# A causal attention and channel-mix block on eight cores: one plan of four stages against eight interleaved streams, ranges of 126 queries and 64x64 tiles of TensorE

## The chip, the cores and the metric

One Trainium2 chip, all eight NeuronCores, each with a program of its own data and no exchange between them. The metric is the device time of the slowest core in microseconds (us). A core has TensorE (PE; its weight loads are shown apart as PEld), VectorE (DVE), ScalarE (ACT), GpSimd (POOL) and SyncE (SP); DMA transfers are issued from the queues of SP, ACT and POOL and share 16 DMA engines.

## The reference

The input `x` has 4096 tokens of 256 channels. All is in float32.

```python
x = x + attention(layernorm(x), wq, wk, wv, wo)     # 16 heads of 16 channels, causal, softmax(q k / 4)
x = x + ffn(layernorm(x), W_r, W_k, W_v, mu_r, mu_k)
# ffn: xr, xk = mu * x + (1 - mu) * x_prev (the token before);
#      sigmoid(xr @ W_r.T) * (square(relu(xk @ W_k.T)) @ W_v.T)
```

Every row of the softmax needs its own maximum subtracted, and a query sees only the keys up to its own position.

## The kernel before

**Division of the work.** A core owns 9 runs of queries: eight runs of 62 tokens and a small one (called mini) of 16, each with the token before it, so 504 + 17 = 521 query columns. Run r sees `RUN_KEYS[r]` keys (624, 1120, ... 4096). Every core computes the keys and values of all 4096 tokens. The sequence is cut into 8 chunks of 512 tokens (`NT`) and 32 key blocks of 128 (`KB`); the 16 heads form 8 pairs and 4 groups g of 4 heads.

**Float16 in parts.** Keys and queries are split into a high and a low float16 half. A head has a column of 64 rows in the tile `keys`: three bands of 16 rows with the halves, 9 rows that carry the causal mask, 2 rows for the row maximum. Two heads e = 0, 1 stand one above the other in 128 partitions; in `queries` the 64 rows of the other head are zero. The bands are put in place by DMA (`put_band`, lines 461 to 469).

**Preparation.** `x` is loaded twice, by tokens (for the variance) and turned (`xT`). TensorE projects `xT` (line 1060, keys and queries; 1071, values). The reciprocal deviation of each token goes from GpSimd to DRAM and comes back as a row copied to 128 partitions (lines 526, 540), DVE multiplies the projection by it (870), ACT makes the high half (709), GpSimd the low one (654), and DMAs place the bands. Queries go to DRAM and back (548, 559).

**Maxima.** For a group g, run r, chunk c and pair, TensorE makes 126 x 512 scores (two heads by 63 queries, line 1089), masks (`masked`, 1027) and DVE takes their maximum (888). After all runs and chunks of a group the maxima are negated, turned and loaded into `queries` (`negmax`, `turn_max`, `m_load`).

**Scores and sums.** For a block of keys, TensorE makes the turned scores, 128 keys by up to 504 queries, one matmul for each head (line 1132), ACT takes the exponential of two heads at once (732) into one of 6 slots of `mixed`, and TensorE multiplies it with the values, 4 heads at a time in four column tiles of 32 (1168). At the end of a group the 504 columns are turned and divided. After the fourth group the output projection and the channel mix run over three tiles of tokens (1201, 1227, 1236, 1216).

**Order.** `make_plan` writes all steps as one list, and each engine walks it, takes its own steps in that order and waits on semaphores. Group 0's maxima come before any score; then group g's scores run beside group g + 1's maxima, laid out by a time that the plan gives each step. Seven PSUM banks serve: four for scores (two heads by two), three as a ring for all else (`own_bank`); the eighth collects the sums.

## Time and profile before

| What | Value |
|---|---|
| Median of 2 runs | 539.94 us (539.11 to 540.78) |
| Profiled execution | 540.76 us, span 538.9 us on the slowest core |
| Spans of the eight cores | 531.5 to 538.9 us, granted clock 0.834 to 0.842 |
| Busy PE / PEld / DVE / ACT / POOL | 399.1 / 193.2 / 254.6 / 205.9 / 50.6 us |
| Moved by DMA | 28051 packets, 24.96 MB; 17893 of them under 512 B |
| Chain that ended last | PE 55%, DMA 17%, SP's queue 10%, issue 8% |

Busy time of an engine is the time in which at least one of its instructions is under way. "Idle before" is the wait ahead of a group, with what ended it. PE's and PEld's times overlap.

### The profile page before, as it was taken

The page shows a single profiled execution, that of the slowest core. Times are in us where ns is not written, and L with a number is a line of the kernel's source. Part 1 is how long each engine was busy: PE and PEld are TensorE (multiplying, and loading weights), DVE is VectorE, ACT ScalarE, POOL GpSimd, SP SyncE. Part 2 cuts the span into 40 slices and gives each one's busy share as a digit, 9 for nine tenths or more (in the row PEclk, how much of TensorE's full clock was granted, in tenths as well). Part 3 has the DMA queues.
Part 4 walks back from the last instruction along what each step waited for, and adds up shares of the span by engine and source line. Part 5 has one row for each costly group of instructions (what it writes and reads, how often), then busy time and mean ns, then how long its engine had stood idle before and what let it go on. Part 6 is the DMA issues. An engine that isn't in the chain of part 4 may idle for free.

```text
span 538.9 us, 7268 instructions; the slowest of 8 cores (531.5 to 538.9 us)
## 1 busy us (share of the span) xinstructions
PE 399.1 (74%) x2517; PEld 193.2 (36%) x2517; DVE 254.6 (47%) x534; ACT 205.9 (38%) x268; POOL 50.6 (9%) x67
## 2 busy tenths in 40 slices
PE   0700047067198129999999999999999999999877
PEld 0300024023053015763334543444533443234555
DVE  5600133072493017616888678886688700010163
ACT  1000012000110002235666656666565687866532
POOL 7300134010240007000000000000000000000010
PEclk9965558557567657887999999999999998999959
DMA  7496999991598968311000000000000000000001
GB/s 214 90 35 31 86 68 191 76 223 11 108 11 157 129 69 155 51 35 45 0 1 1 4 1 2 0 2 1 3 1 1 2 1 2 0 1 2 1 1 40
DMA packets 28051, 24.96 MB, mean 46 GB/s; under 512 B 17893, under 2 KB 21878, under 8 KB 28018
## 3 DMA queue, kind: packets, MB, share of 16 engines
q1 hardware_dynamic: 26210, 22.26, 33.4%
q0 software_dynamic: 832, 2.10, 3.0%
q8 instruction: 23, 0.38, 0.3%
q10 hardware_dynamic: 976, 0.14, 0.2%
q14 instruction: 10, 0.08, 0.1%
HBM read 17.08 MB, written 1.09 MB: 34 GB/s over the span
## 4 chain that ended last, share of the span: by engine, by line
PE 55%; DMA 17%; SPq 10%; issue 8%; DVE 5%; ACT 3%; POOL 1%; ACTq 0%; POOLq 0%; DVEq 0%
PE banks L1089 14%; PE banks L1132 13%; PE ctx_ps L1168 13%; DMA rstd_k<-rstd 6%; DMA rstd_row<-rstd_k 6%; PE banks L1071 4%; PE banks L1027 4%; DMA queries<-q_parts 3%; SPq L468 3%; ACT mixed L732 2%; PE banks L1201 2%; SPq L559 2%; DMA q_parts<-ctx_sb 2%; PE banks L1216 2%; SPq L512 2%
## 5 line engine op out<-in xcount | busy, mean ns | idle before, releaser
L888 DVE TENSOR_REDUCE row_max<-banks 126x1 f32<-126x512 f32 x288 | 183.0, 684 | 64.8 <-PE banks L1027 40.8
L732 ACT ACTIVATE mixed<-banks,pow_out 128x1008 f32<-128x1008 f32 (+5 forms) x188 | 168.4, 936 | 90.6 <-PE banks L1132 69.3
L1089 PE MATMUL banks<-keys,queries 128*126 128x512 f16 (+7 forms) x344 | 117.5, 400 | 59.0 <-DVE mixed L870 21.5
L1132 PE MATMUL banks<-queries,keys 128*128 128x504 f16 (+7 forms) x512 | 100.7, 297 | 3.4 <-ACT mixed L732 2.2
L1089 PEld LDWEIGHTS banks<-keys,queries 128*126 128x126 f16 x344 | 43.9, 142 | 123.0 <-issue 112.2
L1168 PE MATMUL ctx_ps<-mixed,values 128*32 128x504 f32 (+7 forms) x1024 | 83.4, 424 | 0.0
L870 DVE TENSOR_TENSOR mixed<-banks,rstd_row 128x512 f32<-128x512 f32 (+1 forms) x18 | 11.5, 684 | 90.9 <-DMA rstd_row<-rstd_k 57.8
L709 ACT CAST mixed<-mixed 128x1024 f16<-128x1024 f32 x8 | 8.4, 1047 | 116.2 <-DVE mixed L870 115.8
L1132 PEld LDWEIGHTS banks<-queries,keys 128*128 128x128 f16 x512 | 38.7, 99 | 39.4 <-issue 23.7
L1039 PE MATMUL banks<-eye,early 128*128 128x128 f32 x12 | 3.3, 428 | 62.5 <-issue 47.4
L1060 PE MATMUL banks<-shared,wkT 128*128 128x512 f32 x64 | 38.1, 760 | 3.0 <-issue 2.5
L1071 PE MATMUL banks<-wvT,shared 128*128 128x256 f32 x128 | 37.2, 449 | 0.0
L1071 PEld LDWEIGHTS banks<-wvT,shared 128*128 128x128 f32 x128 | 28.4, 226 | 6.3 <-issue 1.4
L1168 PEld LDWEIGHTS ctx_ps<-mixed,values 128*32 128x32 f32 x1024 | 22.3, 109 | 21.8 <-issue 14.8
L700 ACT ACTIVATE values<-banks,rstd 128x256 f32<-128x256 f32 x32 | 13.2, 474 | 43.0 <-PE banks L1071 35.1
L670 POOL MEMSET mixed<- 128x4 f32 x1 | 0.1, 104 | 290.4 <-PE ctx_ps L1168 290.4
L1039 PEld LDWEIGHTS banks<-eye,early 128*128 128x128 f32 x12 | 2.1, 217 | 63.3 <-issue 63.3
L930 DVE RECIPROCAL recip<-banks 126x16 f32<-126x16 f32 (+1 forms) x8 | 1.6, 206 | 48.2 <-PE banks L1177 48.2
L1060 PEld LDWEIGHTS banks<-shared,wkT 128*128 128x128 f32 x64 | 15.3, 247 | 22.9 <-issue 22.9
L654 POOL TENSOR_TENSOR mixed<-mixed 128x1024 f16<-128x1024 f32 x8 | 16.4, 2064 | 72.4 <-ACT mixed L709 72.4
L801 DVE BATCH_NORM_STATS2 bn<-values 128x6 f32<-128x256 f32 x32 | 11.2, 412 | 17.3 <-DMA values<-core_x 17.3
L1027 PE MATMUL banks<-tri,eye_big 62*128 62x63 f16 (+1 forms) x144 | 17.8, 195 | 0.0
(111 smaller groups left out, 217.5 us busy)
## 6 DMA issues: line engine op xcount, KB each, us to landing
values<-core_x SPq DMA_DIRECT2D x8, 512.0 KB, 12.2
shared<-core_xT SPq DMA_DIRECT2D x8, 512.0 KB, 22.0
keys<-mixed SPq DMA_DIRECT2D x24, 128.0 KB, 7.8
rstd_row<-rstd_k SPq DMA_DIRECT2D x3, 512.0 KB, 9.9
keys<-mixed POOLq DMA_DIRECT2D x12, 128.0 KB, 10.8
keys<-core_key_rows SPq DMA_DIRECT2D x6, 256.0 KB, 24.4
keys<-mixed SPq DMA_DIRECT2D x16, 64.0 KB, 7.4
queries<-q_parts SPq DMA_DIRECT2D x6, 126.0 KB, 13.2
```

The lines of the kernel that those rows point to most:

```text
L468: eng.dma_start(keys[first:first + DK, PAIRS // 2 * oc:PAIRS // 2 * (oc + 1), span], source[64 * e:64 * e + 64, part % 2, oc, 0:span.stop ...
L654: nc.gpsimd.tensor_tensor(low, product[:, n % 2, :, 0:w], high, ALU.subtract).then_inc(lo_ready, 1)
L700: last = nc.scalar.activation(dst, bank[:, D * k:D * (k + 1)].rearrange("p (h d) -> p h d", d=DK), ACT.Identity, scale=rstd[:, kb:kb + 1])
L732: nc.scalar.activation(probs[:, s % PSLOTS, :, 0:w], scores[:, 2 * (s % 2):2 * (s % 2) + 2, 0:w], ACT.Exp, scale=pow_out[:, 5:6]).then_inc ...
L870: nc.vector.tensor_tensor(product[:, n % 2, oc, 0:w], bank[:, 0:w], rstd_row[:, part % RSLOTS, first:first + w], ALU.mult)\
L888: nc.vector.reduce_max(row_max[:, g % 2, BANDS * x + r, c:c + 1], bank[0:2 * RC, 0:w], AXX)\
L1027: return nc.tensor.matmul(dst, left, right, start=False, stop=True)
L1060: last = nc.tensor.matmul(bank[:, 0:w], wT[name][:, c, P * oc:P * (oc + 1)], src, start=(c == 0), stop=(c == NC - 1))
L1071: last = nc.tensor.matmul(bank[:, D * k:D * (k + 1)], xT[:, j, c, t0:t0 + P], wT["wv"][:, c], start=(c == 0), stop=(c == NC - 1))
L1089: last = nc.tensor.matmul(dst, queries[:, pair(g, x), r].rearrange("p e q -> p (e q)"), keys[:, pair(g, x), T * c:T * c + w], start=True, ...
L1132: last = nc.tensor.matmul(out[:, e, n * k:n * (k + 1)], keys[:, pair(g, h), P * kb:P * (kb + 1)], queries[:, pair(g, h), i0 - 1:BANDS, e], ...
L1168: last = nc.tensor.matmul(ctx_ps[32 * i:32 * i + 32, MAIN - n:MAIN], values[:, v0:v0 + 32], probs[:, (first + x) % PSLOTS, e, n * k:n * (k ...
```

## The change

- **Plan.** Eight streams (loads, keys, queries, values, maxima, scores, sums, finished tokens) are each in order, and a fixed string of letters, `ORDER`, merges them.
- **Ranges.** The eight runs form 4 ranges R of two runs, 126 queries. A unit of attention is a range and a group, 16 units in all, the short ranges first; a block of scores holds four key blocks of 126 columns (`make_blocks`). Each range's tokens are finished while later ranges compute.
- **64x64 tiles.** Maxima: two heads of the same row half, each on a tile of its own (line 1059), so 128 x 512 scores are two matmuls. Scores: for each key block and pair, four matmuls of 64 keys by 126 queries, two row halves by two column halves (1100). The zero halves of `queries` are gone. The causal mask of the turned scores moves from a matmul to a selection on GpSimd after the exponential (665); maxima keep theirs as matmuls (972).
- **Preparation.** Tokens are scaled by GpSimd (619; the first chunk by DVE and ACT), turned on TensorE (1008, 1003) and copied by ACT; `xT`, the DRAM rows of deviations and the queries' round trip are gone. ACT takes the high half straight from PSUM, DVE the low half (855). Each chunk's bands are placed apart; those of chunks 6 and 7 wait for the maxima ahead of them in the plan.
- **Maxima after DVE.** Splitting them into two float16 parts moves to GpSimd (647 to 654), once per unit.
- **Fillers.** 27 matmuls on `ones` at the start, and 2 + 1 + 9 + 3 matmuls into `ctx_ps`, which nobody reads, in the last tile.

SyncE's queue at the start of the program, before (`values` holds x; `core_` names are DRAM inputs):

```order
L500 DMA shared<-core_xT 128x1024
L498 DMA values<-core_x 128x1024 x2
L522 DMA rstd_q<-rstd 126x4x1
L524 DMA rstd_q<-rstd 17x1
L500 DMA shared<-core_xT 128x1024
L526 DMA rstd_k<-rstd 128x4x1
L540 DMA rstd_row<-rstd_q 128x521
L500 DMA shared<-core_xT 128x1024
L492 DMA early<-core_wv 128x2x256
L526 DMA rstd_k<-rstd 128x8x1
L540 DMA rstd_row<-rstd_k 128x512
L498 DMA values<-core_x 128x1024
```

and now:

```order
L507 DMA early<-core_wv 128x2x256
L517 DMA values<-core_x 128x1024
L523 DMA queries<-core_query_rows 11x4608 x2
L525 DMA keys<-core_key_rows 11x4x1024 x2
L517 DMA values<-core_x 128x1024
L525 DMA keys<-core_key_rows 11x4x1024 x2
L517 DMA values<-core_x 128x1024
L525 DMA keys<-core_key_rows 11x4x1024 x2
L517 DMA values<-core_x 128x1024
L465 DMA keys<-halves 16x4x1024 x8
L525 DMA keys<-core_key_rows 11x4x1024 x2
```

The turned copy and the round trips of the deviations left the queue; the mask rows follow the chunk they belong to.

TensorE in the middle of attention, before (L1089 maxima, L1132 scores, L1168 sums):

```order
L1168 MATMUL ctx_ps<-mixed,values 32x504 x4
L1089 MATMUL banks<-keys,queries 126x512 x3
L1132 MATMUL banks<-queries,keys 128x504 x2
L1089 MATMUL banks<-keys,queries 126x512
L1132 MATMUL banks<-queries,keys 128x504 x2
L1089 MATMUL banks<-keys,queries 126x512
L1168 MATMUL ctx_ps<-mixed,values 32x504 x4
```

and now, in the last range (L1059 maxima, L1100 scores, L1134 sums):

```order
L1059 MATMUL banks<-keys,queries 64x512 x2
L972 MATMUL banks<-eye_big,tri 64x62 x2
L1100 MATMUL banks<-queries,keys 64x126 x16
L1059 MATMUL banks<-keys,queries 64x512 x2
L1134 MATMUL ctx_ps<-probs,values 32x126 x16
L1059 MATMUL banks<-keys,queries 64x512 x2
L1100 MATMUL banks<-queries,keys 64x126 x32
```

Two matmuls of 504 columns became sixteen of 126 on quarter tiles; four sums of 504 columns became sixteen of 126.

TensorE after the last maximum, now (L1200 and L1181 belong to the third tile of tokens):

```order
L1100 MATMUL banks<-queries,keys 64x126 x16
L1181 MATMUL banks<-late,shared 126x256 x2
L1100 MATMUL banks<-queries,keys 64x126 x32
L1134 MATMUL ctx_ps<-probs,values 32x126 x16
L1100 MATMUL banks<-queries,keys 64x126 x16
L1134 MATMUL ctx_ps<-probs,values 32x126 x16
L1100 MATMUL banks<-queries,keys 64x126 x32
L1134 MATMUL ctx_ps<-probs,values 32x126 x16
L1100 MATMUL banks<-queries,keys 64x126 x16
```

Only scores and sums of the last unit and the remains of the tile are left there.

```diff
+FREED_CHUNKS = 3
+PACED_CHUNKS = (6, 7)
...
+HSLOTS = 3
+MAX_SLOTS = 4
+FIRST_ON_DVE, FIRST_ON_ACT = (0, 1), (2, 3)
+WARM_WAVES = 27
...
+def runs_of(R):
+
+    return [2 * R, 2 * R + 1] + ([BANDS] if R == 0 else [])
...
+def make_blocks(R):
+
+    whole, last = SLOT_BLOCKS[2 * R + 1], min(KB, SLOT_BLOCKS[2 * R + 2])
+    blocks, at = [[]], 0
+    for kb in range(last):
+        first = 0 if kb < whole else RC
+        if at + TQ - first > T or kb == whole - 1:
+            blocks.append([])
+            at = 0
+        blocks[-1].append((kb, at, first))
+        at += TQ - first
+    return blocks
...
+def max_steps(R, g):
+
+    whole = [(n, c) for c in range(NT) for n, r in enumerate(runs_of(R)[0:2]) if T * (c + 1) <= RUN_KEYS[r]]
+    return [("max", R, g, n, c, e) for n, c in whole + [(0, "rest")] for e in range(2)]
...
+    keys = [("wstat", "wk"), ("stats", 0), ("rstd", 0), ("wscale", "wk"), ("first_scale",), ("wturn", "wk")] + normal(1)
+    for j in range(NT):
+        keys += turned(j) + (normal(j + 2) if j + 2 < NT else []) + projected(j)
...
+ORDER = (
+    "llllkkllkllklkqlkkllvkkkkqkklvqkklqkkqkkqkkkvkkqkkvkqkkqkvqqqqvvlvqkkkvlkkvvvkmmmmlkmlmkkkkkvmvmkvmv",
+    "mmkmkmmmmkmkmmmvkkvvkkmmkmmvmmvkmmmmkmkkvfmkmmmkkmmmmmmmkkkvmmkmmvmmvvmmsvmssmvsmsmmpvpmsmmpmsmsvmkv",
...
-    plan += part_steps(0) + [("q_store", 0, 0), ("x_load", 4), ("q_store", 1, 0)]
...
+    streams = {letter: iter(steps) for letter, steps in make_streams().items()}
+    return [next(streams[letter]) for letter in "".join(ORDER)]
...
-                        sp.dma_start(rstd_k[T * chunk[0]:T * (chunk[-1] + 1)].rearrange("(k p) -> p k", p=P),
-                                     rstd[:, TB * chunk[0]:TB * (chunk[-1] + 1)],
-                                     allow_slow_non_contiguous=True).then_inc(rstd_stored[part], 16)
-                elif kind == "rstd_load":
...
-                    size = src.shape[0]
-                    sp.dma_start(rstd_row[:, part % RSLOTS, 0:size], src.unsqueeze(0).broadcast_to([P, size]))\
-                        .then_inc(row_loaded[part % RSLOTS], 16)
...
-                    to = (q_parts, q_parts_mini)[mini][n].rearrange("e d a t -> (e d) a t")
-                    for oc in range(2):
-                        sp.dma_start(to[:, PAIRS // 2 * oc:PAIRS // 2 * (oc + 1)],
-                                     (q_hi, q_lo)[n][:, oc, MAIN * mini:Q if mini else MAIN]).then_inc(q_stored[n][mini], 16)
...
+                elif kind == "band" and step[2] < PARTS - 1:
+                    _, which, band, e = step
+                    sp.wait_ge(hi_ready, number["project", which, 1] + 1)
+
+                    sp.wait_ge(max_done, maxima_before[step])
+                    put_band(sp, which, band, False, (e,))
...
-                elif kind == "split":
-                    n, w = number[step], Q if step[1] == "q" else T
-                    pool.wait_ge(hi_ready, n + 1)
-                    free_parts(pool, step[1])
-                    high, low = halves(step[1])
-                    nc.gpsimd.tensor_tensor(low, product[:, n % 2, :, 0:w], high, ALU.subtract).then_inc(lo_ready, 1)
...
+                    for p, i, src in tiles:
+                        last = nc.gpsimd.tensor_scalar(src[0:p], src[0:p], rstd[0:p, i:i + 1], 1.0, ALU.mult, ALU.mult)
+                    last.then_inc(scaled, 1)
...
+                    nc.gpsimd.tensor_scalar(neg_max[:, slot, 1, :, 0:len(runs_of(R))], neg_max[:, slot, 0, :, 0:len(runs_of(R))], 1 / BIG, 1.0, ALU.mult, ALU.mult)\
+                        .then_inc(max_high_ready, 1)
+                    for negated, (high, _) in parts:
+                        last = nc.gpsimd.tensor_scalar(high, negated, 1 / BIG, 1.0, ALU.mult, ALU.mult)
+                    last.then_inc(max_high_ready, 1)
+                    pool.wait_ge(max_high_ready, 2 * (unit(R, g) + 1))
+                    for scaled_max, (high, low) in scaled_parts:
+                        last = nc.gpsimd.tensor_tensor(low, scaled_max, high, ALU.subtract)
+                    last.then_inc(max_parts_ready, 1)
...
+                    for kb, at, first in BLOCKS[R][b]:
+                        for n in range(2):
+                            if kb == own_block(2 * R + n + 1):
+                                at += RC * n - first
+                                own = probs[0:RUN, s % PSLOTS, :, at:at + RC]
+                                nc.gpsimd.affine_select(own, own, [[0, 2], [1, RC]], ALU.is_ge, 0.0, base=-1, channel_multiplier=-1)\
+                                    .then_inc(probs_masked, 1)
...
+                    nc.scalar.copy(xqT[:, c, 0:QM] if which == "q" else xT[:, which, c], bank).then_inc(xT_ready, 1)
...
+                    nc.scalar.copy(dst, bank[:, 0:D].rearrange("p (h d) -> p h d", d=DK)).then_inc(v_ready, 1)
+                elif kind == "project":
+                    _, which, oc = step
+                    act.wait_ge(work_ready, u + 1)
+                    if oc == 0:
+                        free_halves(act, which)
+                    nc.scalar.copy(halves(which)[0][:, oc], bank).then_inc(hi_ready, 1)
...
-                    nc.vector.tensor_tensor(product[:, n % 2, oc, 0:w], bank[:, 0:w],
-                                            rstd_row[:, part % RSLOTS, first:first + w], ALU.mult)\
-                        .then_inc(product_ready, 1)
+                        free_halves(dve, which)
+                    high, low = halves(which)
+                    nc.vector.tensor_tensor(low[:, oc], bank, high[:, oc], ALU.subtract).then_inc(lo_ready, 1)
...
+                        nc.vector.reduce_max(row_max[:, slot, e, n, c:c + 1], bank, AXX).then_inc(max_done, 1)
...
+            def keep_streaming(waves):
+
+                for _ in range(waves):
+                    nc.tensor.matmul(ctx_ps[:, 0:P], eye[:], values[:, 0:P], start=True, stop=True)
...
+            pe.wait_ge(ones_ready, 6)
+            for _ in range(WARM_WAVES):
+                nc.tensor.matmul(ctx_ps[:, 0:P], ones[:], ones[:], start=True, stop=True)
...
+                elif kind == "xturn":
+                    _, which, c = step
+                    if which != 0:
+                        pe.wait_ge(scaled, number["scale", which] + 1)
...
+                        for k in range(TB):
+                            if which == 0 and c == 0:
+                                pe.wait_ge(first_scaled[k], 1)
+                            last = nc.tensor.transpose(bank[:, P * k:P * (k + 1)], x_in[:, which, k, P * c:P * (c + 1)], eye[:])
...
-                    own = P * own_block(r + 1) - T * c
-                    for n, x in enumerate((0, 1) if h == 2 else (h,)):
-                        dst = bank[0:2 * RC, SMALL * n:SMALL * n + w]
-                        last = nc.tensor.matmul(dst, queries[:, pair(g, x), r].rearrange("p e q -> p (e q)"),
-                                                keys[:, pair(g, x), T * c:T * c + w], start=True, stop=not 0 <= own < w)
-                        if 0 <= own < w:
-                            last = masked(dst[:, own:own + RUN], tri[:].rearrange("k e q -> k (e q)"), eye_big[:, 0:RUN])
...
+                    parts, w = remainders(R) if c == "rest" else ([(n, c, 0)], T)
+                    for n, c, at in parts:
+                        r = runs_of(R)[n]
+                        own, size = own_keys(r)
+                        own -= T * c
+                        inside = 0 <= own < w
+                        for x in range(2):
+                            last = nc.tensor.matmul(bank[head_rows(x, 64), at:at + w], queries_of(g, x, e, slice(RS * r, RS * (r + 1))),
+                                                    keys_of(g, x, e, T * c, w), start=True, stop=not inside,
+                                                    tile_position=(64 * e, 64 * x))
+                        if inside:
+                            for x in range(2):
+                                last = masked(bank[head_rows(x, 64), at + own:at + own + size], tri[64 * e:64 * e + RUN],
+                                              eye_big[64 * e:64 * e + RUN, 0:size], (64 * e, 64 * x))
...
-                        kbs, i0, n = BLOCKS[b]
-                        for k, kb in enumerate(kbs):
+                        for kb, at, first in BLOCKS[R][b]:
+                            columns = slice(RS * (2 * R + (first > 0)), RS * (2 * R + 2))
                             for e in range(2):
-                                last = nc.tensor.matmul(out[:, e, n * k:n * (k + 1)],
-                                                        keys[:, pair(g, h), P * kb:P * (kb + 1)],
-                                                        queries[:, pair(g, h), i0 - 1:BANDS, e], start=True,
-                                                        stop=(kb != own_block(i0)))
-                            if kb == own_block(i0):
-                                for e in range(2):
-                                    last = masked(out[:, e, n * k:n * k + RC], eye_big[:], tri[:, 0])
+                                for half in range(2):
+                                    last = nc.tensor.matmul(out[head_rows(half, 64), e, at:at + TQ - first],
+                                                            keys_of(g, h, e, P * kb + 64 * half, 64),
+                                                            by_run(queries_of(g, h, e, columns)), start=True, stop=True,
+                                                            tile_position=(64 * e, 64 * half))
                     last.then_inc(scores_ready, 1)
...
-                            last = nc.tensor.matmul(ctx_ps[32 * i:32 * i + 32, MAIN - n:MAIN], values[:, v0:v0 + 32],
-                                                    probs[:, (first + x) % PSLOTS, e, n * k:n * (k + 1)],
-                                                    start=(kb == 0), stop=(kb == KB - 1), tile_position=(0, 32 * i))
+                            last = nc.tensor.matmul(ctx_ps[32 * i:32 * i + 32, first:TQ], values[:, v0:v0 + 32],
+                                                    probs[:, slots[x], e, at:at + TQ - first], start=(kb == 0),
+                                                    stop=(kb == BLOCKS[R][-1][-1][0]), tile_position=(0, 32 * i))
...
+                    if t == TILES[-1] and g1 == GROUPS:
+                        keep_streaming(2)
...
+                    if t == TILES[-1] and c1 == NC:
+                        keep_streaming(1)
+                elif step == ("attn", TILES[-1]):
+                    attn_half(step, 1).then_inc(work_ready, 1)
+                    keep_streaming(9)
```

## Rows read from the trace of the kernel before

**Rows 1.** The page, forty equal slices of the span: GB/s moved by DMA.

```profile
GB/s 214 90 35 31 86 68 191 76 223 11 108 11 157 129 69 155 51 35 45 0 1 1 4 1 2 0 2 1 3 1 1 2 1 2 0 1 2 1 1 40
```

**Rows 2.** Stretches: span; busy us (count) per engine; PE clock, DMA share, GB/s.

```profile
0.00:110.00 110.00, 27.69 (x78) 15.94 (x78) 26.15 (x84) 9.54 (x14) 26.84 (x35) 0.70 0.93 100
110.00:245.00 135.00, 92.16 (x269) 51.02 (x269) 61.75 (x133) 18.15 (x34) 21.57 (x27) 0.67 0.69 96
245.00:505.00 260.00, 254.75 (x2053) 108.94 (x2057) 151.82 (x273) 168.78 (x197) 0.00 (x0) 0.98 0.01 2
505.00:539.00 34.00, 24.53 (x130) 17.30 (x118) 14.91 (x44) 9.46 (x24) 2.20 (x5) 0.77 0.05 16
```

**Rows 3.** Chain of waits: start us, length us, what.

```profile
19.32 31.33 DMA rstd_k<-rstd
...
94.49 15.57 DMA queries<-q_parts
...
312.44 1.00 PE ctx_ps L1168 x32
...
323.82 0.98 PE ctx_ps L1168 x8
```

**Rows 4.** Groups by shape: busy us, mean ns; idle before and its releaser.

```profile
L888 DVE TENSOR_REDUCE row_max<-banks 126x1 f32<-126x512 f32 x288 | 183.0, 684 | 64.8 <-PE banks L1027 40.8 <-PE banks L1089 23.1
...
L732 ACT ACTIVATE mixed<-banks,pow_out 128x1008 f32<-128x1008 f32 x64 | 68.1, 1101 | 34.6 <-PE banks L1132 27.1 <-PE banks L1027 7.2
L1089 PEld LDWEIGHTS banks<-keys,queries 128*126 128x126 f16 x344 | 43.9, 142 | 123.0 <-issue 112.2
...
L1132 PEld LDWEIGHTS banks<-queries,keys 128*128 128x128 f16 x512 | 38.7, 99 | 39.4 <-issue 23.7
...
L801 DVE BATCH_NORM_STATS2 bn<-values 128x6 f32<-128x256 f32 x32 | 11.2, 412 | 17.3 <-DMA values<-core_x 17.3
...
L870 DVE TENSOR_TENSOR mixed<-banks,rstd_row 128x512 f32<-128x512 f32 x16 | 10.1, 685 | 59.1 <-DMA rstd_row<-rstd_k 57.8 <-PE banks L1060 1.2
```

**Rows 5.** The same grouping without shapes (page, part 5), the scores of line 1132.

```profile
L1132 PE MATMUL banks<-queries,keys 128*128 128x504 f16 (+7 forms) x512 | 100.7, 297 | 3.4 <-ACT mixed L732 2.2
```

**Rows 6.** TensorE in order of time, 331 to 337 us: start, length, instructions.

```profile
331.73 0.24 PE L1027 MATMUL banks<-eye_big,tri 62*126 62x62 f16 x1
331.90 0.56 PE L1132 MATMUL banks<-queries,keys 128*128 128x441 f16 x2
332.39 0.23 PE L1027 MATMUL banks<-tri,eye_big 62*128 62x63 f16 x2
...
335.32 0.65 PE L1089 MATMUL banks<-keys,queries 128*126 128x512 f16 x2
335.80 0.54 PE L1132 MATMUL banks<-queries,keys 128*128 128x441 f16 x2
336.18 0.38 PE L1089 MATMUL banks<-keys,queries 128*126 128x512 f16 x1
```

**Rows 7.** All engines in order of time, the first 28 us.

```profile
7.15 3.85 DVE L843 TENSOR_SCALAR early<-early,wk_mean_var,pow_out 128x256 f32<-128x256 f32 x2
...
11.14 1.09 PE L1039 MATMUL banks<-eye,early 128*128 128x128 f32 x4 [11.14 <-DVE early L843]
...
24.25 3.68 PE L1060 MATMUL banks<-shared,wkT 128*128 128x512 f32 x8
```

**Rows 8.** All engines in order of time, the last 34 us.

```profile
506.30 0.66 PE L1177 MATMUL banks<-eye,ctx_sb 128*126 128x128 f32 x4 [0.70 <-ACT ctx_sb L746]
...
526.76 3.62 PE L1216 MATMUL banks<-rstd_row,shared 128*126 128x256 f32 x16
...
536.38 0.23 SPq L595 DMA_DIRECT2D out_mini<-shared  x1
```

**Rows 9.** DMA issues: count, KB each, median us from issue to landing.

```profile
keys<-mixed SPq DMA_DIRECT2D x24, 128.0 KB, 7.8
...
queries<-max_turned SPq DMA_DIRECT2D x16, 2.0 KB, 1.7
```

1206 lines of the change are left out of this document (547 added, 659 removed).

## The prediction

> **What bounds the kernel now.** I cut the span into stretches first [rows 2]: TensorE is busy for 27.7 of the first 110 us and 92 of the next 135, then for 254.8 of 260 us between 245 and 505, and for 24.5 of the last 34. In the long stretch DVE has 152 us of work and ACT 169: TensorE is the bound there, for 260 us. The first 245 us are bound by preparation. DMA moves 90 GB/s or less in most slices there [rows 1], since much of it is small pieces, though it reaches 214 GB/s in the first slice, and the chain shows what is waited for: 31.3 us until the deviations have reached DRAM, 15.6 us for queries to come back from it [rows 3].
>
> The sum has three parts, the time to the first maximum, the time from there to the last maximum, and the end. It is made against the profiled execution, 538.9 us of span and 1.9 us around it, 540.8 us, 0.9 us above the median of 539.9.
>
> **Part 1, to the first maximum: 45 us.** Before, the first maximum came at 110 us, when the queries had landed (94.49 + 15.57) [rows 3]. The round trips, the turned copy of x and the 126-byte pieces of the queries are gone. What is left on TensorE ahead of the first maximum, by the new plan: 3 weight turns at 1.09 us [rows 7], 10 turned half chunks of four transposes of the same shape, also 1.09 each (0.66 later [rows 8]; the mean granted clock of this stretch is 0.70 [rows 2]), 8 projection steps of four matmuls (1.84 each, half of 3.68 [rows 7]) and 7 value steps of four matmuls of 256 columns (0.9 each by [rows 8], 3.62 / 16 x 4): 3 + 11 + 15 + 6 = 35 us. The first weights turned at 11.1 us, after a DVE scaling that took 3.85 us for two instructions beside a long GpSimd memset [rows 7]; the memset of `queries` is gone, so I start the work at 8 us: 43, and 2 for waits. DMA must bring 8.9 MB by then (seven chunks of x, weights, queries, mask rows, four placements): 42 us at the 214 GB/s of the first slice, 89 us at the 100 GB/s of the first 110 us [rows 1, 2]. Pieces are now 2 KB or more, so I take the first rate; 89 us is the upper end.
>
> **Part 2, from the first to the last maximum.** TensorE's work, at prices of the warm stretch, where one instruction starts after another:
> - *Sums.* Columns stay the same. Four key blocks of 126 columns and four heads took 1.00 us for 32 instructions (0.25 a block), eight of 504 columns 0.98 [rows 3]. Now 68 blocks of 126 and 15 of 63 in each of 4 groups: 272 x 0.25 + 60 x 0.13 = 76 us, as before.
> - *Scores.* 83 key blocks x 4 groups x 2 pairs = 664 quads of four 64x64 matmuls. No row shows tiles in two row halves at once. Lower end: all four stream together, a fourth of 504 columns; two matmuls of 441 take 0.38 us [rows 6], so 126 take 0.055, in all 36 us. Upper end: the old rate for the same columns, 100.7 us [rows 5] over the 604 such pieces of 126 queries, 0.167, in all 111 us. The sums are nearest: there four tiles side by side run one matmul and its weights every 0.031 us (1.00 / 32). With four of one pass and as many weights a quad is then near 0.10: I take 66 us.
> - *Maxima.* 288 units of 512 columns, now two matmuls side by side. One matmul of 512 columns starts 0.24 us after the other (335.32 to 335.80 for two) [rows 6]. If the units of the other row half overlap fully it is 0.12 each, 35 us; without overlap 0.26 with a second weight load, 75 us. DVE frees one bank at a time, so about half can overlap: 0.18, 52 us. 32 remainders and the masks: 5 us.
> - *Drains.* Two matmuls of 441 columns take 0.49 us before a mask of 62 rows and 0.38 before another full one, and the mask itself 0.17 for 62 columns [rows 6]. A change of the array's shape thus costs about 0.1 us. Masks now have the maxima's shape, those of the scores are gone, and 80 sums steps cost two changes each: 16 us.
>
> The sum is 76 + 66 + 52 + 5 + 16 = 215 us. The last unit's scores and sums (8 of 75 block pairs, 17 us) come after the last maximum: 198. The rest in this part: 25 value steps at 0.9, 10 projection steps at 1.84 [rows 7], 8 turns at 0.66 [rows 8], 15 turned maxima at 0.23, four tiles of tokens at some 4.8 (16 matmuls of 256 or 126 columns at 0.23 or less, 8 transposes at 0.16), in all 23 + 18 + 5 + 3 + 19 = 68. Together 266 us; TensorE was busy 98% of the long stretch [rows 2], here two others are nearly full, so 3% are added: 275 us.
>
> DVE in the same part: 288 reductions at 0.635 (183.0 / 288 [rows 4]) = 183, remainders 9, 10 low halves at 0.69 and two chunks of statistics at 2 us [rows 4] = 11, 15 negated maxima 4, four tiles 16: 223 us. ACT: 146 exponentials at 1.05 (1.10 for the 1008 columns of most [rows 4]), copies of values, turned tokens, halves and sums some 35: 188 us. Both are hidden under TensorE's 266; if it turns out cheaper, DVE is late next. GpSimd's new masks and maximum parts are hidden as units run ahead of their scores; the 4 placement DMAs of a unit land in 1.7 us each [rows 9]. The paced placements of chunks 6 and 7 stand in SP's queue before those loads, and wait for maxima that are older in the plan, so I cost them at nothing; without that cover each would hold the scores for a placement, 7.8 us [rows 9].
>
> **Part 3, the end: 41 us.** After the last maximum a chain through DVE, GpSimd, TensorE, ACT and DMA, 5 us; then 18 exponentials at 1.10, 20 us. Last, one tile of 126 tokens: copy, turn, divide, turn back, output projection, statistics, power, two projections and a gate on small pieces; its counterparts are 0.2 to 0.8 us each, some 22 of them, and the last store takes 2.5 us of its own (issue at 536.4, end 538.9 [rows 8]): 16 us. The fillers write a bank that nobody reads and stand where TensorE waits; they cost at most 15 x 0.1 us.
>
> 45 + 275 + 41 + 1.9 = **363 us**, 33% below 540.
>
> **Two rules weighed.** The 128-column weight loads of the scores take 99 ns and the 126-column ones of the maxima 142 [rows 4]. The Trainium skill, "TensorE: Matmul & The Clock Gate", section Weight-path perf modes, says that the fast weight load wants exactly 128 columns, and "TensorEngine Tiling (Array Packing)", Gotcha 2, that column tiling turns it off; the trace agrees with the first. By it the 2656 loads of 64 columns gain nothing from it, and if they stand in line the scores go to the upper end. The same page, Key Properties, says that a change of tiling mode, not of tile, drains the engine; [rows 6] agree with the first half, and no row shows the second.
>
> **The rivals.**
> - *DVE becomes the bound.* Scores at 0.055 and maxima at 0.12 bring TensorE to 266 - 30 - 17 = 219 us, under DVE's 223. Then part 2 is 223 and 3 to 5%, 232: **320 us**. For it: sums run four tiles together. Against: two row halves were never together here, and short matmuls carry their weights.
> - *Tiles share one path for weights.* Scores 0.167, maxima 0.26: 266 + 45 + 23 = 334, with 2% 341: **429 us**. For it: 142 ns for a load of 126 columns. Against: eight loads of 32 columns are hidden in each sum.
> - *Preparation stays bound by DMA.* First maximum at 89 us; later work is less crowded, so of the 44 us some 35 stay: **398 us**. For it: 100 GB/s in the first 110 us. Against: most packets there were under 512 B.
> - *Slower.* A switch between the row halves drains the array as a change of shape does, in each of the 2656 score matmuls and 640 maxima matmuls. At 0.1 us this is 330 us more, **690 us**. It decides from 0.055 us a matmul (3296 x 0.055 = 181, so 544 us). For it: the 62-row mask costs 0.17 us. Against: that is a change of the tile's shape, and sums change column tiles at no visible cost.
> - *The string does not mesh.* A step whose partner is late holds all behind it on every engine, and the new overlap is lost: part 2 is TensorE's 266 plus a fifth, **410 us**.
>
> **How the numbers follow.** The forecast, 335 to 390 us, has 0.50; DVE as the bound 0.15; weights in line 0.13; late DMA 0.08; no meshing 0.09; slower 0.03; 0.02 that several add up to no change. I take the range from 320 to 420: it holds the forecast, the fast rival's value, late DMA, and no meshing, and leaves out most of the weights-in-line case and what lies below 320, some 0.2. A measurement of this kernel tells about 2% (11 us) from no change. Faster by over 2%: 0.95; within: 0.02; slower: 0.03.
>
> **What would show it.** The first maximum at 45 us and no gap at its DMA; TensorE near full from about 80 us to the last maximum; a quad of scores in 0.10 us, a lone unit of maxima in 0.24 and two together in less than 0.48; ACT's exponentials still 1.10 us; DVE's reductions in sum 190 us and their idle time ended by TensorE. Wrong: reductions back to back with TensorE waiting for `max_done` (fast rival); a quad at 0.16 or more; idle TensorE ended by DMA past 60 us; GpSimd named as a releaser of sums, since its masks have no row here; row switches that show as gaps of 0.05 us or more between score matmuls.

## The result, and the profile after

The changed kernel takes 341.53 us in the median of 12 runs (338.83 to 360.3), the kernel before 541.24 us in the median of 10 (538.77 to 557.47). The ratio is 0.6311, with a 95% interval of 0.6285 to 0.6336: 37% faster. In some executions a few cores show a lower granted clock for the first half; this ratio leaves those executions out, and below I compare cores that are not touched by it. The forecast was 363 us, 21 us too high. Of the profiled execution (340.82 us, span 339.0 us) the page says, for its slowest core:

```profile
span 339.0 us, 15506 instructions; the slowest of 8 cores (333.4 to 339.0 us)
...
PE 306.4 (90%) x6776; PEld 211.1 (62%) x6776; DVE 249.6 (74%) x538; ACT 215.5 (64%) x317; POOL 73.0 (22%) x213
...
PE   8769989999979999999999999999998998887995
...
DVE  2687278988667887888788798888997988970022
ACT  1325434335757775777666777888787787888932
...
PEclk9979999999999999999999999999999999999999
...
GB/s 157 287 198 173 132 156 187 88 168 82 51 75 20 4 6 13 8 35 70 36 4 19 5 5 4 4 3 4 19 4 17 7 2 4 4 5 6 15 4 15
...
PE 67%; DVE 9%; DMA 7%; issue 7%; ACT 4%; POOL 2%; SPq 2%; POOLq 0%; ACTq 0%; DVEq 0%
```

The last row is the share of each engine in the chain that ended last. The reader is to see two things. TensorE is at 8 or 9 in nearly all slices from the fourth on, where it was busy for 27.7 of the first 110 us before [rows 2], and DMA moves 132 to 287 GB/s in the second to the sixth slice, which now lie between 8 and 51 us; before, those slices (13 to 81 us) moved 90 or less [rows 1]. And DVE stands at 6 to 9 beside TensorE up to the last maximum, 74% of the span against 90%.

The same execution cut at the prediction's own borders, the first and the last maximum (columns: span, busy us and count per engine, granted clock, DMA share, GB/s):

```profile
0.00:46.81 46.81, 38.17 (x179) 26.51 (x179) 26.74 (x103) 16.40 (x33) 27.71 (x58) 0.96 0.86 185
46.81:301.72 254.91, 239.17 (x5914) 162.29 (x5915) 215.47 (x410) 176.04 (x247) 42.39 (x146) 1.00 0.17 34
301.72:339.00 37.28, 29.05 (x685) 22.28 (x685) 7.39 (x25) 23.03 (x37) 2.85 (x10) 1.00 0.04 10
```

So the parts are 46.8, 254.9 and 37.3 us, where 45, 275 and 41 were forecast. These rows answer to [rows 2]: the granted clock, 0.70 and 0.67 in the first 245 us before, is now 0.96 and up. TensorE is busy for 38.2 of the first 46.8 us, where it stood still for 82 of the first 110. The costliest groups of the page (busy us, mean ns; idle before and its releaser), which answer to [rows 4, 5]:

```profile
L873 DVE TENSOR_REDUCE row_max<-banks 128x1 f32<-128x512 f32 x288 | 181.0, 684 | 27.8 <-PE banks L1059 19.5
L730 ACT ACTIVATE probs<-banks,pow_out 128x1008 f32<-128x1008 f32 (+3 forms) x164 | 162.4, 1034 | 36.0 <-PE banks L1100 33.8
...
L1134 PE MATMUL ctx_ps<-probs,values 128*32 128x126 f32 (+1 forms) x2656 | 84.9, 264 | 5.2 <-issue 4.8
...
L1100 PE MATMUL banks<-queries,keys 59*64 59x126 f16 (+1 forms) x2656 | 68.5, 215 | 5.7 <-ACT probs L730 2.9
...
L1059 PEld LDWEIGHTS banks<-keys,queries 59*64 59x64 f16 x704 | 28.0, 104 | 31.6 <-DVE row_max L873 14.6
```

L873 is the reduction of a maximum, L730 the exponential, L1134 the sums, L1100 the scores, L1059 the maxima. The last row is new: TensorE's weight load for a maximum waits 14.6 us for DVE to have read a bank, while DVE's reductions wait 19.5 us for TensorE. Each waits for the other, which is what two nearly level engines look like.

TensorE in order of time, in the middle of the attention (start us, length us, instructions; lengths overlap the next start, so the price is the distance between starts; `[0.56 <-issue]` is idle time in which the profile shows nothing that was waited for):

```profile
250.14 0.39 PE L1100 MATMUL banks<-queries,keys 59*64 59x126 f16 x14
250.33 0.40 PE L1059 MATMUL banks<-keys,queries 59*64 59x512 f16 x2
250.43 0.33 PE L1100 MATMUL banks<-queries,keys 59*64 59x126 f16 x5
...
257.01 0.41 PE L1059 MATMUL banks<-keys,queries 59*64 59x512 f16 x4
257.35 1.07 PE L1134 MATMUL ctx_ps<-probs,values 128*32 128x126 f32 x32
258.35 0.41 PE L1059 MATMUL banks<-keys,queries 59*64 59x512 f16 x4
258.59 0.54 PE L1100 MATMUL banks<-queries,keys 59*64 59x126 f16 x32
258.96 0.38 PE L1059 MATMUL banks<-keys,queries 59*64 59x512 f16 x2
259.27 1.06 PE L1134 MATMUL ctx_ps<-probs,values 128*32 128x126 f32 x29
260.89 0.41 PE L1134 MATMUL ctx_ps<-probs,values 128*32 128x126 f32 x3 [0.56 <-issue]
```

Two units of maxima in the two row halves take 0.24 us together before scores of the same tile shape (258.35 to 258.59), 0.34 before sums, which have another shape (257.01 to 257.35). Eight quads of scores have a length of 0.54, 0.07 each; the next maxima start after 0.37 already, on tiles that are free by then, so this length is an upper figure. A lone unit among scores is followed after 0.10 us (250.33 to 250.43), as both have one shape and different tiles work at once. The sums take 1.00 us for 32, as before [rows 3].

### The profile page after: what moved, and what is told of

It reads as the page before. It is cut to its first block, busy times and chain, and to the rows that moved or that the text cites. A ratio compares the mean times of both kernels' runs of the same rounds, so it can differ in the third digit from the quotient of the medians.

```text
span 339.0 us, 15506 instructions; the slowest of 8 cores (333.4 to 339.0 us)
## 1 busy us (share of the span) xinstructions
PE 306.4 (90%) x6776; PEld 211.1 (62%) x6776; DVE 249.6 (74%) x538; ACT 215.5 (64%) x317; POOL 73.0 (22%) x213
## 4 chain that ended last, share of the span: by engine, by line
PE 67%; DVE 9%; DMA 7%; issue 7%; ACT 4%; POOL 2%; SPq 2%; POOLq 0%; ACTq 0%; DVEq 0%
PE ctx_ps L1134 20%; PE banks L1059 14%; PE banks L1100 10%; PE banks L1041 7%; PE banks L1022 7%; DVE row_max L873 6%; DMA values<-core_x 4%; PE banks L1181 4%; DMA queries<-ctx_sb 3%; ACT probs L730 3%; PE banks L1200 1%; PE banks L1008 1%; DVE bn L787 1%; PE banks L972 1%; POOL shared L619 1%
## 5 line engine op out<-in xcount | busy, mean ns | idle before, releaser
L873 DVE TENSOR_REDUCE row_max<-banks 128x1 f32<-128x512 f32 x288 | 181.0, 684 | 27.8 <-PE banks L1059 19.5
L730 ACT ACTIVATE probs<-banks,pow_out 128x1008 f32<-128x1008 f32 (+3 forms) x164 | 162.4, 1034 | 36.0 <-PE banks L1100 33.8
L1059 PE MATMUL banks<-keys,queries 59*64 59x512 f16 (+3 forms) x704 | 86.2, 358 | 5.1 <-DMA queries<-ctx_sb 1.5
L1134 PE MATMUL ctx_ps<-probs,values 128*32 128x126 f32 (+1 forms) x2656 | 84.9, 264 | 5.2 <-issue 4.8
L1134 PEld LDWEIGHTS ctx_ps<-probs,values 128*32 128x32 f32 x2656 | 63.9, 109 | 22.0 <-issue 18.8
L1100 PE MATMUL banks<-queries,keys 59*64 59x126 f16 (+1 forms) x2656 | 68.5, 215 | 5.7 <-ACT probs L730 2.9
L1100 PEld LDWEIGHTS banks<-queries,keys 59*64 59x64 f16 x2656 | 52.2, 106 | 17.9 <-issue 11.3
L665 POOL TENSOR_SCALAR_AFFINE_SELECT probs<-probs 62x126 f32<-62x126 f32 x64 | 18.7, 293 | 146.8 <-ACT probs L730 146.3
L1059 PEld LDWEIGHTS banks<-keys,queries 59*64 59x64 f16 x704 | 28.0, 104 | 31.6 <-DVE row_max L873 14.6
L705 ACT CAST halves<-banks 128x512 f16<-128x512 f32 x16 | 9.4, 586 | 28.2 <-PE banks L1022 28.2
L699 ACT COPY values<-banks 128x256 f32<-128x256 f32 x32 | 11.9, 374 | 16.3 <-PE banks L1041 12.6
L855 DVE TENSOR_TENSOR halves<-banks,halves 128x512 f16<-128x512 f32 x16 | 10.8, 686 | 9.5 <-ACT halves L705 9.5
L619 POOL TENSOR_SCALAR values<-values,rstd 128x256 f32<-128x256 f32 x28 | 13.0, 483 | 0.7
```

What stands on the lines that cost most here:

```text
L619: last = nc.gpsimd.tensor_scalar(src[0:p], src[0:p], rstd[0:p, i:i + 1], 1.0, ALU.mult, ALU.mult)
L665: nc.gpsimd.affine_select(own, own, [[0, 2], [1, RC]], ALU.is_ge, 0.0, base=-1, channel_multiplier=-1)\
L699: nc.scalar.copy(dst, bank[:, 0:D].rearrange("p (h d) -> p h d", d=DK)).then_inc(v_ready, 1)
L730: nc.scalar.activation(probs[:, s % PSLOTS, :, 0:w], scores[:, 2 * (s % 2):2 * (s % 2) + 2, 0:w], ACT.Exp, scale=pow_out[:, 5:6]).then_inc ...
L873: nc.vector.reduce_max(row_max[:, slot, e, n, c:c + 1], bank, AXX).then_inc(max_done, 1)
L1059: last = nc.tensor.matmul(bank[head_rows(x, 64), at:at + w], queries_of(g, x, e, slice(RS * r, RS * (r + 1))), keys_of(g, x, e, T * c, w), ...
```

## The experiments

Three theories were set against each other for the attention: TensorE alone is the bound; DVE's reductions are; or both are so near level that neither gives much alone. The whole times of e1 to e3 and e5 to e7 are also moved by a granted clock of 0.81 in part of the run (shown further down), so beside them I take one stretch that runs at 0.98 or 1.00 in all of them: from the ninth to the fifteenth copy of a finished sum (L740 on ACT), that is six of the sixteen units of range and group. In the changed kernel it is this row (core 5, the slowest; over its eight cores the stretch takes 119.4 to 121.6 us, 120.5 in the mean):

```profile
190.50:311.73 121.23, 110.54 (x3216) 78.15 (x3214) 99.52 (x185) 94.86 (x117) 11.41 (x44) 1.00 0.02 6
```

**e1, half of each reduction.**
```
- nc.vector.reduce_max(row_max[:, slot, e, n, c:c + 1], bank, AXX)
+ nc.vector.reduce_max(row_max[:, slot, e, n, c:c + 1], bank[:, 0:T // 2], AXX)
```


> The changed kernel with the 288 reductions of whole chunks reading 256 of their 512 columns (half of each maximum left out; TensorE still writes all 512). A reduction then costs about 0.36 us instead of 0.635 (reductions of 384 and 160 columns take 0.55 and 0.32), some 79 us of DVE's 250. Changed kernel: 341.5 us. Theory A, TensorE bounds the middle and DVE is hidden: 333 to 340 us, since TensorE's 306 us of work stay. Theory B, DVE bounds it and TensorE waits for banks: at most 322 us, TensorE's work and the ends. Theory C, the two are about level and each loses time to the other's bursts: 324 to 332 us.

Measured: 351.3 us (349.95 to 361.57) with two cores at the lower clock; the other six have spans of 329.5 to 332.4, against 333.4 to 339.0 in the changed kernel. The stretch on core 2:

```profile
185.45:304.43 118.98, 108.96 (x3216) 77.56 (x3214) 63.59 (x185) 94.91 (x117) 11.44 (x44) 1.00 0.02 6
```

DVE loses 36 us of work and the stretch 2.3 (2.2 by the means of all eight cores, 118.3 against 120.5). DVE is not the bound by itself.

**e2, half of the sums.** Of each block of key blocks only the first and the last are summed, 160 of 332.
```
- for kb, at, first in BLOCKS[R][b]:
+ for kb, at, first in BLOCKS[R][b][0:1] + BLOCKS[R][b][-1:]:
```


> The changed kernel with 160 of the 332 key blocks in the sums (the matmuls of the others left out; scores, exponentials and maxima all stay), 43 us less on TensorE at 0.25 us a block. Theory A (TensorE bounds): 298 to 306 us. Theory B (DVE bounds): 333 to 340 us. Theory C (level): 315 to 330 us, DVE near 97% busy in the middle.

Measured: 339.79 us (328.25 to 341.47) with four cores at the lower clock; cores 2 to 5 have 319.8 to 321.6. The stretch on core 2:

```profile
181.16:293.96 112.80, 101.55 (x2499) 65.28 (x2496) 96.75 (x185) 94.28 (x118) 11.45 (x44) 0.98 0.02 6
```

Of the 3216 matmuls of the stretch 717 are gone. At eight for a key block these are 90 blocks, 22 us at 0.25 each; the stretch is 8.4 us shorter (7.5 by the means of all cores). TensorE is not the bound by itself either.

**e3, both.** The edits of e1 and e2 together.


> Both cuts at once (half of each reduction's columns, half of the key blocks in the sums). DVE falls to about 170 us and TensorE to 263. Theory A: as with the sums alone, 298 to 306 us. Theory B: as with the reductions alone or a little less, 310 to 320. Theory C: the gains add up beyond either alone, 285 to 300 us, with TensorE and ACT next to each other as bounds.

Measured: 325.89 us (322.43 to 328.25), cores 0 to 5 at 299.9 to 305.5. The stretch on core 2:

```profile
173.04:277.06 104.02, 92.58 (x2496) 60.08 (x2496) 63.85 (x184) 93.01 (x118) 11.41 (x44) 1.00 0.02 6
```

It is 17.2 us shorter, where the two edits alone gave 2.3 and 8.4, in sum 10.7. More together than the sum of each: the two engines are nearly level, and each stands in for the other when one is relieved. The same in whole spans of untouched cores: about 6, 17 and 34 us. ACT's 93.0 us are then level with TensorE's 92.6.

No theory named all three numbers. With the 2 us around the span the untouched cores stand for some 333, 322 and 305 us: the first in the range of A, just above C's 324 to 332; the second in C's, far from A's 298 to 306; the third above C's 285 to 300. What decides is the pattern: A is refuted by e2, B by e1, and only level engines give more together than the sum of each.

**e4, the stages one after another.** The same steps, but all that prepares keys, queries and values stands in the string ahead of the first maximum.
```
- return [next(streams[letter]) for letter in "".join(ORDER)]
+ plan = [next(streams[letter]) for letter in "".join(ORDER)]
+ early = ("w_load", ..., "project", ..., "band", "ones", "value")
+ return [step for step in plan if step[0] in early] + [step for step in plan if step[0] not in early]
```


> The changed kernel with the merged string split in two: every step of loading, scaling, turning, projecting, placing and values first, then maxima, scores, sums and finished tokens in the order that they have now. Same instructions, same tiles. If the overlap of preparation with attention is worth what it hides: in the changed kernel the first maximum is at 47 us and the last keys are placed at some 150 us; TensorE's preparation after 47 us (values, projections, turns, some 45 us) then stands alone and DVE (reductions 190 us) starts late: 375 to 395 us. Rival, the gain is in cheaper tiles and transfers and the order is worth little: 342 to 355 us.

Measured: 386.74 us (385.7 to 387.47), ratio 0.7122 (0.7085 to 0.716), inside what was expected: 45 us more than the changed kernel. Not all of this is the order. In the profiled execution cores 0, 1, 6 and 7 have a granted clock of 0.81 from 60 to 100 us (the clock shown further down) and spans of 382.3 to 384.9 us; cores 2 to 5 have 365.4 to 371.7, where the changed kernel has 333.4 to 339.0. So on untouched cores the interleaving is worth some 30 us of the 200, below what was expected. Two stretches of core 3 show how they are lost:

```profile
90.00:120.00 30.00, 11.32 (x180) 5.95 (x184) 20.31 (x38) 3.43 (x7) 4.00 (x23) 0.54 0.14 37
120.00:160.00 40.00, 34.34 (x1084) 25.34 (x1081) 30.46 (x56) 27.25 (x41) 6.95 (x28) 0.92 0.03 8
```

After the last projection there are at first only maxima to do: DVE has 20.3 us of work in 30, TensorE 11.3, and its granted clock falls to 0.54, near its lower level of 1.2 GHz. In the next 40 us, where TensorE has work again, it is back at 0.92. On the cores with 0.81 before it, it comes back later: core 6 still has 0.64 from 130 to 160 us.

**e5, each quad of scores twice.**
```
- for kb, at, first in BLOCKS[R][b]:
+ for kb, at, first in [block for block in BLOCKS[R][b] for _ in range(2)]:
```


> The changed kernel with every key block's four score matmuls issued twice in a row (the second overwrites the first): 664 quads more on TensorE, nothing more on the other engines. It measures a quad by itself. In the changed trace 32 score matmuls (8 quads) stand in 0.54 to 0.60 us, 0.07 a quad. Theory A, TensorE bounds and all four tiles stream together: 664 x 0.07 = 46 us more, 380 to 390 us. Theory B, DVE bounds, the quads go into gaps of TensorE: 350 to 365 us. Rival, the weights of four tiles stand in line (0.10 to 0.16 a quad): 66 to 106 us more, 405 us and above.

**e6, each full-width pair of maxima twice.**
```
+ for x in range(2 if w == T else 0):
+     nc.tensor.matmul(bank[head_rows(x, 64), at:at + w], ..., tile_position=(64 * e, 64 * x))
```


> The changed kernel with the two matmuls of each of the 288 whole units of maxima issued twice, the second pair overwriting the first: 288 units more on TensorE and nothing on DVE. In the changed trace two units of different row halves stand in 0.24 us. If row halves still overlap with the doubled streams (each half has twice the columns, so a pair takes 0.48 instead of 0.24): 288 x 0.12 = 35 us more if TensorE bounds, 370 to 378 us. Rival, only neighbours overlap and a lone unit costs 0.22 in full: 55 to 65 us more, 395 to 405 us. DVE as the bound: below 360 us.

**e7, scores on 64x128 tiles.** Two matmuls with 128 keys in place of four with 64; the same products.
```
- for half in range(2):
-     last = nc.tensor.matmul(out[head_rows(half, 64), e, ...], keys_of(g, h, e, P * kb + 64 * half, 64), ...,
-                             tile_position=(64 * e, 64 * half))
+ last = nc.tensor.matmul(out[:, e, at:at + TQ - first], keys_of(g, h, e, P * kb, P), ..., tile_position=(64 * e, 0))
```


> The changed kernel with the scores on two 64x128 tiles instead of four of 64x64: two matmuls of 128 keys by 126 queries a key block, 1328 instead of 2656, the same columns at a time. Maxima stay on 64x64. If the count of instructions and weight loads prices a quad (0.07 us for four against 0.053 of streaming): some 10 us less, 328 to 335 us. Rival: scores and maxima no longer share a shape, and the change of shape costs about 0.1 us as between a full matmul and a mask before; some 300 changes more, 25 to 35 us more, 365 to 378 us.

Measured: e5 402.53 us (399.76 to 403.66), ratio 0.7439 (0.7393 to 0.7484); e6 385.54 (383.62 to 407.12), 0.7087 (0.7046 to 0.7127); e7 361.79 (361.33 to 362.54), 0.6675 (0.6637 to 0.6714). All eight cores of the three profiled executions have a mean granted clock of 0.91 to 0.92, and so have most cores of their other executions, so these times and ratios hold the cost of that clock too. The stretch at full clock of e5 (core 0), e6 (core 6) and e7 (core 0), in this order:

```profile
223.09:367.90 144.81, 127.33 (x4604) 96.19 (x4600) 101.21 (x184) 96.06 (x117) 11.46 (x44) 1.00 0.02 6
```
```profile
220.66:352.68 132.02, 126.73 (x3497) 84.53 (x3484) 100.73 (x185) 95.19 (x118) 11.40 (x44) 1.00 0.02 6
```
```profile
209.54:333.41 123.87, 118.38 (x2498) 74.74 (x2492) 101.79 (x185) 94.99 (x118) 11.45 (x44) 1.00 0.02 5
```

e5: 4604 - 3216 = 1388 matmuls more, 347 quads, for 23.6 us: 0.068 us a quad, not 0.10. e6: 144 pairs more (half of the 288 full-width matmuls of the stretch) for 10.8 us, 0.075 a pair; DVE has 101 us of work beside it, so part of the price may be hidden. e7 is 2.6 us slower in the stretch, 2%. By the means of all eight cores the three are 23.6, 11.6 and 3.4 us. TensorE in order of time in e7, where the scores are line 1099:

```profile
262.14 0.40 PE L1099 MATMUL banks<-queries,keys 59*128 59x126 f16 x8
262.47 0.41 PE L1059 MATMUL banks<-keys,queries 59*64 59x512 f16 x4
262.81 0.40 PE L1099 MATMUL banks<-queries,keys 59*128 59x126 f16 x8
```

Two units of maxima now take 0.34 us ahead of scores, not 0.24, and four key blocks 0.33. A change between 64x64 and 64x128 tiles costs 0.1 us; less that, a key block is (0.33 - 0.1) / 4 = 0.058, under the 0.068 of four smaller tiles. By these figures the 64x64 tiles are slightly dearer themselves, and pay because scores and maxima then have one shape.

The whole times of e5 to e7 are 61, 44 and 20 us above the changed kernel's, more than the changed work costs. The rest is this:

**The clock of 0.81.** Two cores of one and the same run of e1, first core 6, then core 2:

```profile
60.00:170.00 110.00, 108.45 (x2039) 71.35 (x2037) 56.33 (x155) 63.66 (x106) 22.05 (x78) 0.81 0.24 47
170.00:180.00 10.00, 9.94 (x266) 6.79 (x259) 5.34 (x18) 7.71 (x13) 3.02 (x9) 0.88 0.31 66
180.00:190.00 10.00, 9.47 (x169) 5.80 (x168) 5.91 (x17) 5.72 (x10) 0.54 (x3) 1.00 0.01 3
```
```profile
60.00:170.00 110.00, 105.02 (x2389) 70.33 (x2390) 62.24 (x179) 72.54 (x121) 23.63 (x82) 1.00 0.23 50
```

In 110 us core 6 gets through 2039 matmuls, core 2 through 2389, and their spans are 348.1 and 331.9: the low clock costs 16 us. In e5 to e7 it can be read from pairs of cores that escaped it in other executions (mean clock 0.985 and up): their spans are 381.7 and 381.9 us in e5, 356.4 to 363.1 in e6 and 338.7 to 343.2 in e7, against 333.4 to 339.0 in the changed kernel. So the added work costs some 45 us in e5, as expected for scores on a TensorE that bounds (380 to 390 us in all). In e6 it costs some 23, less than the 35 expected for that case, which fits a DVE that is nearly level. In e7 it costs some 3 us, where a gain of some 10 or a loss of 25 to 35 was expected: both sides were wrong about the size.

**e8, no fillers at all.** Both the 27 waves at the start and those in the last tile are gone.
```
- WARM_WAVES = 27
+ WARM_WAVES = 0
-     for _ in range(waves):
+     for _ in range(0):
```


> The changed kernel without the 27 matmuls at the start and without the 15 in the last tile. If they pay: the first 35 us run at the lower clock again for a stretch, as the kernel before did (four transposes 1.09 us instead of 0.6), 3 to 6 us more at the start and 1 to 2 in the last tile, 345 to 350 us. Rival: the other work wakes the clock as early and nothing changes, 340 to 343 us; or the fillers delay real work: below 339 us.

Measured: 350.81 us median of five (338.08 to 354.12). Two of them (338.08 and 341.18) were free of the clock of 0.81 on all cores, and the ratio 0.6271 (0.6222 to 0.6319) is theirs. The expectation failed: without fillers the kernel is no slower. But the last tile does slow down, as core 6 shows (its last sums start at 320.20, span 336.3, so 16.1 us):

```profile
325.00:336.30 11.30, 5.95 (x18) 4.51 (x18) 2.48 (x8) 2.42 (x7) 0.55 (x1) 0.69 0.04 11
```

On all eight cores the time from the last copy of sums to the end is 14.3 to 15.6 us, in the changed kernel 13.1 to 13.3. So fillers gain at one end and seem to lose at the other; e9 to e12, all on one chip, take them apart.

**e9, the changed kernel again,** without an edit.


> The changed kernel itself, so that the variants beside it are read against runs on the same chip. Expected 339 to 342 us. If a lower granted clock such as the 0.81 in the stretch from 25 to 180 us of e5, e6 and e7 belongs to the chip of that call, it shows here or not at all; if it belongs to kernels that keep TensorE at 96% busy, this one shows at least 0.97 in every stretch from 60 to 300 us, as it did before.

Measured: 340.3 us (339.95 to 341.41), ratio 0.6304 (0.625 to 0.6359). Every core shows 0.98 or more in the mean. In single stretches it can be less (cores 0, 1, 4 and 5 have 0.94 from 150 to 180 us, under the 0.97 expected), but no core stays at 0.81.

**e10, no fillers at the start, those of the last tile kept.**
```
- WARM_WAVES = 27
+ WARM_WAVES = 0
```


> Only the 27 filler multiplications ahead of the first transpose are gone; those of the last tile stay. If fillers are worth nothing (e8 at 338 us with neither kind), 337 to 341 us. If those of the last tile were worth something in e8 and those of the start cost it, this is 1 to 3 us below e8. The rival, that the start fillers buy clock, says 343 or more.

Measured: 336.42 us (335.63 to 337.97), ratio 0.6229 (0.6181 to 0.6277); its four runs all lie below the four of e9. It beats both kernels, by 3.9 us over the changed one. Core 2, its last 12 us:

```profile
322.00:334.00 12.00, 7.55 (x48) 5.97 (x47) 3.75 (x12) 2.68 (x8) 0.55 (x1) 1.00 0.04 11
```

The last tile runs at a clock of 1.00 and takes 14.0 us (last sums at 320.13, span 334.1), 2 us less than in e8: the fillers of the last tile are worth these 2 us. At the start the clock goes the other way (TensorE of e10, core 1):

```profile
10.95 1.99 PE L1008 MATMUL banks<-eye,values 128*128 128x128 f32 x8
...
13.70 6.35 PE L1022 MATMUL banks<-shared,wkT 128*128 128x512 f32 x8 [0.55 <-ACT shared L689]
```

Without fillers the first transposes take 1.99 us (1.32 in e9, core 0) and the first projection 6.35 (3.67 in e9). Yet the first maximum starts only 0.7 us later in the mean of the eight cores, at 45.1 us (43.0 to 47.1) against 44.4 in e9 (43.3 to 46.0). The chain of e10 shows why: on core 2 it waits from 3.8 to 18.2 us for a chunk of x from DMA, then for DVE and GpSimd up to 28.5 us, and TensorE's slow start ends before that. The gain appears later. From the ninth to the fifteenth sum e10 needs 118.0 us and e9 120.0 (both core 2, both at 1.00; 117.4 to 118.0 against 119.6 to 121.4 over all cores). Part of this is where the stretch is cut, since e10's holds 24 matmuls less. Another part is time in which TensorE waits for nothing that the profile shows: between 50 and 320 us its matmuls on core 2 stand still so for 6.2 us in e9 and for 3.5 in e10. In e9 4.8 of the 6.2 are ahead of sums, often in the middle of a step (as at 260.89 us above). Why 54 instructions less at the start (the 27 fillers are two records each) change that is open. No run tells it, and e12, also without them, has 5.0 us on its core 2.

**e11, no pacing of the last two chunks' parts.**
```
- sp.wait_ge(max_done, maxima_before[step])
- pool.wait_ge(max_done, maxima_before[step])
```


> The key parts of the last two chunks are no longer held back on SP and POOL until named maxima are read. If the pacing does nothing that ends last, within 1 us of the control. The rival, that unpaced moves of the parts put transfers in front of the queries' rows or the streams' other loads, says 2 to 5 us slower; that a maximum waits for a paced part says 1 to 3 us faster.

Measured: 341.5 us median (338.28 to 354.36), ratio 0.6267 (0.6191 to 0.6343), not to be told from e9 (the median holds executions with cores at a lower clock; the other two took 338.28 and 339.07). The pacing is worth nothing that these runs can show.

**e12, e10 and e11 together.**


> Both edits together: no fillers at the start and no pacing of the last two chunks' parts. If the effects add, the sum of e10 and e11 against the control; expected 336 to 341 us, and if below 338 a version that beats the changed kernel.

Measured: 337.93 us median (335.45 to 352.18), ratio 0.6245 (0.6178 to 0.6312). It adds nothing to e10 that these runs can show.

## Why the prediction was right, and where it was off

**The direction and the mechanism** held: TensorE was released from the preparation, the queue of attention work moved ahead of it, and the range 320 to 420 holds the time. What the experiments show of the 200 us is the worth of the order (some 30, e4) and of the 64x64 shape of the scores (some 3, e7). That most of the rest is the preparation without its round trips, 245 us before with TensorE busy for 120 of them [rows 2], is read from the profiles; no run puts the old preparation into the new kernel.

**Part 1 (45 us)** came out at 46.8, near the sum for reasons that were only in part those of the sum. DMA moved 185 GB/s, not 214. The chain of the slowest core holds 15.0 us for a chunk of x and 8.8 for the queries' rows, both DMA, and from 18.8 to 29.0 us the statistics on DVE and the scaling on GpSimd, for which the sum had only its 2 us of waits; most of TensorE's work lies beside these. The last wait of the part is 1.54 us for the queries' rows:

```profile
46.81 0.42 PE L1059 MATMUL banks<-keys,queries 59*64 59x512 f16 x4 [1.54 <-DMA queries<-ctx_sb]
```

On other cores this last wait is not there: on core 0 TensorE works without a gap from 28.2 us to its first maximum at 44.4.

**Part 2 (275 us)** came out at 254.9, and this is the step that failed, by two terms that were too large and one that was too small.
- *Scores: 0.10 a quad, measured 0.068 (e5).* 664 quads are 45 us, not 66. I took the rate of the sums as nearest, since they carry four weight loads too. The lower end of the bound (0.055) was nearer: tiles of both row halves work at once.
- *Maxima: 0.18 a unit, seen at 0.12* where two units stand side by side (0.24 us for two). 288 units are 35 us, not 52. "About half can overlap" was wrong here: a unit that has no partner in the other row half runs beside scores (250.33), and only one just ahead of sums stands alone.
- *The 3% for meshing.* 266 - 21 - 17 = 228 us of TensorE, and the part took 254.9: 12%, 27 us. This is the term that the two others partly hid, and that was luck: with their measured prices and 3% the forecast would have been 45 + 235 + 41 + 1.9 = 323 us. Of the 27 us TensorE stands idle for 15.7 (254.91 less 239.17 busy); the other 11 are steps that took longer than these prices. DVE's share is small by itself: with half of its reductions (e1) the whole span is only 6 us shorter. What makes up the rest is open. The waits in this part (engine, line, releaser: us in total, times, longest):

```profile
DVE row_max L873 <- PE banks L1059: 19.5, 31, 2.4
...
PEld ctx_ps L1134 <- issue: 18.7, 60, 2.2
PEld banks L1059 <- DVE row_max L873: 14.6, 57, 0.8
...
PEld banks L1059 <- issue: 9.2, 28, 1.9
PEld banks L1100 <- issue: 8.3, 21, 0.9
```

Weight loads run beside matmuls, so these waits are not lost in full; 14.6 us of theirs name DVE and 36 name nothing.

The fast rival had the maxima's price (0.12) and was nearer with the scores' (0.055 against 0.068), and its DVE of 223 us is near the 215 measured; its 3 to 5% was what failed there, so that it came out at 320. The truth lies between forecast and rival: neither engine hides behind the other (e1 to e3). The Trainium skill, "TensorEngine Tiling (Array Packing)", section PSUM Bottleneck, warns that after tiling the reading of PSUM may become the limit; the trace agrees in half, with DVE at 82% of the stretch of six units beside a TensorE at 91%.

**The shape-change price of 0.1 us** held: two units take 0.34 us ahead of sums and 0.24 ahead of scores, and 0.34 ahead of the 64x128 scores of e7. That the row halves switch without a drain is shown by the eight quads in 0.54 us; the slower rival would have needed 3.2 us for their 32 matmuls at 0.1. Weights in line is refuted as well: 2656 loads of 106 ns would be 281 us.

**Part 3 (41 us)** came out at 37.3. The chain to the last scores took 5.6 us (301.72 to 307.31, the last 1.64 of it DMA), the exponentials 17.1 (up to 324.4) instead of 20, as only 16 of them fell into it, the last tile 14.1 instead of 16. While the exponentials run, TensorE is as busy as ACT (16.3 and 16.1 us), so the step is not ACT's alone; the row is the stretch, then the chain:

```profile
307.31:324.43 17.12, 16.34 (x552) 12.51 (x552) 1.75 (x6) 16.12 (x18) 0.88 (x3) 1.00 0.04 11
```
```profile
305.63 1.64 DMA queries<-max_turned
307.31 0.64 PE banks L1100 x32
...
323.60 0.78 ACT probs L730
324.43 0.29 POOL probs L665
...
336.16 0.42 DVE shared L943
```

**Costed at nothing:** the pacing (e11 agrees), GpSimd's masks (0.29 us once, in the rows above), and the fillers at most 1.5 us. The last failed: it counted the 15 of the last tile, which gain 2 us, and left out the 27 of the start, which cost 3.9 us (e10).

## What to carry to other kernels

When a change brings a second engine near the first (here 215 us of DVE's work beside TensorE's 228), price the pair, not the larger one: here the part took a tenth more than the larger sum, and relieving DVE alone returned little (2.3 of 36 us). Interleave stages whose bounds differ: one after another they cost some 30 us here (e4). Neighbours in the instruction stream that share a tile shape save the change of shape. Here this won by 3 us although the other shape looks cheaper alone (e7), so weigh the two. Test fillers at each place by themselves.
